# A decoder layer on one core: the first batch's side work gets places and PSUM banks of its own, its loads go over two queues, and the experts' stages run one ahead

## The diff under test

Positions become finer (quarters and halves; the table keeps two lists for each position, one for each half). Batch 0's side work gets a table of its own (`FIRST`) that starts at position -69 where it started at -134, with each job's place written out, and the early jobs of batch 1 in it too. The later batches keep their distances about as they were, moved by fractions to written places (`WHEN`), and the numbers of max chunks at each position are written out for all but the last batch. Side jobs go through seven PSUM banks before position -22, five before -2, and banks 6 and 7 from there on. Batch 0's second half of `qe` buffers lies in the still unused `pr`, so it has two. x, context and weights are loaded from SyncE's queue and ScalarE's queue, the key stack of batch 0 is stored and the position stack loaded from ScalarE's; the pads are zeroed from GpSimd's; the 10.8 us fill of `ks_raw` goes from GpSimd to VectorE. TensorE waits for the three loads that the first products need, and turns the other six weights later. For the experts, TensorE computes the hidden layer of expert e + 1 ahead of the output of e, and one of GpSimd's two steps for the deviation goes to VectorE.

```diff
+    def in_two(j):
+        return [[job[1:] for job in sorted(plan.get(2 * j + i, ()), key=lambda job: job[0])] for i in range(2)]
+
+    def jobs(j):
+        one, two = in_two(j)
+        return one + two
...
+    WHEN = {
+        "ctxT": (11.5, 13, 22, 24),
+        "kp": (13.5, 14.5, 23.5, 25.5),
+        "vp": (55.5, 56.5, 57, 58.75),
+        "qe": (13.5, 15.5, 17.5, 19.5, 22.5, 24, 26, 28.5, 29.5, 35, 35.5, 37.5, 40.5, 42.5, 44.5, 46.5),
+        "sc": (30, 32, 34, 36, 39, 41, 43, 45.5, 48, 50, 52, 54, 57.75, 59.25, 61.25, 63.25),
+        "pt": (33, 35, 37, 39, 42, 44, 46, 48, 51, 53, 55.5, 57.5, 60, 62.5, 64, 66),
+        "pv": (40, 49, 58.25, 67),
+        "so": (50, 68),
+        "xT": (-20.5,),
+        "qk": (-18.5,),
+        "v": (-18,),
+        "soT": (69,),
+        "wp": (70,),
+        "norm1": (71.5,),
+        "x1T": (72,),
+        "cq": (73,),
+        "coT": (2,),
+        "xo": (3,),
+        "norm2": (4,),
+        "x2T": (5.5,),
+        "rl": (6,),
+        "rexp": (8,),
+        "choose": (9,),
+        "cum": (10.5,),
+        "place": (11.75,),
+        "mT": (-9, 4, 17, 30),
+        "co": (26.75, 52.75),
+    }
+
+
+    BESIDE = {"qk": "qksplit", "kp": "ksplit", "sc": "sub", "wp": "dev1", "cq": "qsplit"}
...
+    FIRST = {
+        "xT": (0,),
+        "qk": (0.25,),
+        "wrest": (0.5,),
+        "v": (0.75,),
+        "ctxT": (1, 2, 3, 6),
+        "kp": (2, 3.5, 4.5, 11.5),
+        "vp": (6, 6.5, 7, 7.5),
+        "qe": (8, 9, 10, 11, 12.5, 13.5, 14.5, 15, 15.75, 16.5, 17.75, 18.25, 19.25, 20.25, 21.25, 22),
+        "sc": (14.25, 14.5, 15.5, 16.5, 17.5, 18.5, 19.5, 20.25,
+               21.5, 22.5, 23.5, 24.5, 25.5, 26.5, 27.5, 28.5),
+        "pt": (15, 16, 17, 18, 19, 20, 21, 22, 23, 24, 25, 26, 27, 28, 29, 31),
+        "pv": (18.5, 22.5, 26.5, 31.5),
+        "so": (23.25, 33.5),
+        "soT": (35.5,),
+        "wp": (38,),
+        "norm1": (38.5,),
+        "x1T": (39,),
+        "cq": (40,),
+        "relstore": (11, 12, 14.5, 15.5, 18.5, 19.5, 22.5, 23.5),
+        "biasload": (12.5, 18, 20, 24.5),
+        "xload1": (5,),
+        "cload1": (6,),
+        "xT1": (8,),
+        "qk1": (13.25,),
+        "v1": (13.5,),
+        "sqstore1": (15,),
+        "sqload1": (18, 22, 26, 31),
+        "sqload": (2, 7.5),
+        "kstore": (12,),
+        "onesload": (23.5,),
+        "kload": (15.75,),
+        "qload": (42,),
+    }
+
+    def ahead_of_all(z):
+
+
+        for name, places in FIRST.items():
+
+            b, name1 = (1, name[:-1]) if name[-1] == "1" and name != "norm1" else (0, name)
+            for arg, when in enumerate(places):
+                at(z + when, name1, b, arg)
+                if name1 in BESIDE:
+                    at(z + when, BESIDE[name1], b, arg)
+        at(z + FIRST["qk"][0], "fills", 0)
+        at(z + FIRST["qk"][0], "sqstore", 0)
+        at(z + FIRST["wrest"][0], "skstore", 0)
+        at(z + FIRST["wrest"][0], "eload", 0)
+        at(z + FIRST["cq"][0] + 0.5, "qstore", 0)
+        for g in range(1, NQ):
+            at(-AHEAD + 68 + TT * g, "kload", 0, g)
+            at(-AHEAD + max(79, 69 + TT * g), "qload", 0, g)
+
+    for b in range(B):
+        if b == 0:
+            ahead_of_all(-69)
+        else:
+            ahead(b)
...
+    FIRST_CHUNKS = ((0, 3, 2, 3, 3, 3, 2, 2, 2, 1, 2, 0, 3),
+                    (2, 2, 1, 2, 2, 1, 2, 2, 3, 0, 3, 3, 3),
+                    (3, 0, 2, 2, 2, 3, 2, 2, 3, 1, 2, 2, 2),
+                    (1, 1, 2, 3, 3, 2, 2, 3, 2, 2, 2, 1, 2))
+    CHUNKS = ((0, 3, 2, 3, 1, 3, 2, 3, 3, 0, 3, 0, 3),
+              (1, 2, 1, 3, 2, 1, 1, 2, 3, 1, 3, 3, 3),
+              (1, 2, 2, 1, 3, 0, 2, 3, 3, 2, 3, 2, 2),
+              (1, 1, 2, 3, 3, 2, 2, 3, 2, 2, 2, 1, 2))
...
+            if q < NQ:
+                count = FIRST_CHUNKS[q][i]
+            elif q < NQ * (B - 1):
+                count = CHUNKS[q % NQ][i]
...
-    place_of = {}
+    place_of, used = {}, [0] * 8
     for j in range(J0, J1):
-        for job in plan.get(j, ()):
+        ring = (6, 7, 0, 1, 2, 3, 4) if j < -LEAD else (6, 7, 0, 1, 2) if j < -2 else (6, 7)
+        for job in jobs(j):
             if job[0] in SIDE:
-                place_of[job] = len(place_of)
+                k = ring[len(place_of) % len(ring)]
+                place_of[job] = (k, used[k])
+                used[k] += 1
...
+        qe_of = [[qe[:], qe[:]] for b in range(B)]
...
+        qe_of[0][1] = pr[:, 2:6, :].rearrange("p i s -> p (i s)").rearrange("p (t h s) -> p t h s", t=ST, h=QH)
...
+        first = ob[:].rearrange("p i s -> p (i s)")
...
+                if name == "onesload":
+                    load_ones()
                 if name == "sqstore":
                     for c in range(NP):
                         sp.wait_ge(s_sqp, 4 * b + (1, 3, 4)[c])
                         store_part(b, d_sq, qkp[:, c, 0:S], c, s_sqd)
-                        store_part(b, d_sk, qkp[:, c, S:2 * S], c, s_sqd)
+                        if b:
+                            store_part(b, d_sk, qkp[:, c, S:2 * S], c, s_skd)
...
-            for i, w in enumerate([*w_self, *w_cross]):
-                sp.dma_start(wraw[:, i, :], w).then_inc(s_win, 16)
-            sp.dma_start(wr[:], w_router).then_inc(s_win, 16)
+            load_x(0)
+            sp.dma_start(wraw[:, WQ, :], w_self[WQ]).then_inc(s_win, 16)
             sp.dma_start(posr[:], pos_emb.rearrange("(r p) d -> p r d", p=P)).then_inc(s_win, 16)
+            for i in (WV, WP):
+                sp.dma_start(wraw[:, i, :], w_self[i]).then_inc(s_wrest, 16)
+            load_ctx(0)
+            sp.wait_ge(s_ep, 4)
+            sp.dma_start(d_e, epart[:]).then_inc(s_ed, 16)
             for j in range(J0, J1):
-                for one in plan.get(j, ()):
+                for one in jobs(j):
...
+            act.dma_start(wraw[:, WK, :], w_self[WK]).then_inc(s_win, 16)
+            for i in (XQ, XK, XV, XO):
+                act.dma_start(wraw[:, i, :], w_cross[i - XQ]).then_inc(s_wrest, 16)
+            act.dma_start(wr[:], w_router).then_inc(s_wrest, 16)
+
+            def keep_weights(n, bank, i0, i1):
+                act.wait_ge(s_wt, n)
+                nc.scalar.copy(wT[:, i0:i1, :].rearrange("p w d -> p (w d)"), bank[:, 0:(i1 - i0) * D]
+                               ).then_inc(s_wtc, 1)
+
+            keep_weights(1, banks[0], WQ, WV)
...
+                if name == "wrest":
+                    keep_weights(3, banks[1], WV, XQ)
+                    keep_weights(4, banks[3], XQ, XO + 1)
+                if name == "skstore":
+                    for c in range(NP):
+                        act.wait_ge(s_sqp, (1, 3, 4)[c])
+                        act.dma_start(d_sk[b, :, c].rearrange("d h s -> h d s"), qkp[:, c, S:2 * S]
+                                      ).then_inc(s_skd, 16)
+                if name == "eload":
+                    act.wait_ge(s_ed, 16)
+                    for c in range(NP):
+                        act.dma_start(estack[c:KR:NP, :],
+                                      d_e[:, c].unsqueeze(1).to_broadcast([HD, NP, ST * S])).then_inc(s_est, 16)
...
+                    if b == 0:
+                        bp, gp = 0, g - 2
+                    elif g == 0 and b == 1:
+                        bp, gp = 0, NQ - 2
+                    else:
+                        bp, gp = (b, g - 1) if g else (b - 1, NQ - 1)
+                    if gp >= 0:
+                        act.wait_ge(s_rel[gp % 2][i // 2], 32 * (2 * bp + gp // 2 + 1))
+                    nc.scalar.copy(qe_of[b][g % 2][:, :, i, :],
+                                   bank[:, :].rearrange("p (t s) -> p t s", t=ST)).then_inc(done, 1)
...
-                deviation(mv4[:, e % 2, :, 1], rs4[:, e % 2], s_rs4)
+                nc.gpsimd.tensor_tensor(rs4[:, e % 2], rs4[:, e % 2], minus_half[:, 0:NR], ALU.pow).then_inc(s_rs4, 1)
...
-            transposes(0)
-            for e in range(E):
+            def hidden(e):
                 pe.wait_ge(s_ew[e % NW], 16 * 2 * (e // NW + 1))
                 pe.wait_ge(s_etc, e + 1)
+
+                wait_past(pe, s_ehs, e * (FT // 2))
+                wait_past(pe, s_ehv, e * (FT // 2))
                 for f in range(FT):
                     mm(banks[1 + f][:, 0:CAP], w1s[:, e % NW, f * P:(f + 1) * P], einT[:, e % 2, :]).then_inc(s_eh, 1)
-                if e < E - 1:
-                    transposes(e + 1)
+
+            def output(e):
                 pe.wait_ge(s_ehs, (e + 1) * (FT // 2))
                 pe.wait_ge(s_ehv, (e + 1) * (FT // 2))
...
+            transposes(0)
+            hidden(0)
+            transposes(1)
+            for e in range(E):
+                if e + 1 < E:
+                    hidden(e + 1)
+                if e + 2 < E:
+                    transposes(e + 2)
+                output(e)
 
```

More of the change, by code:

```diff
@@ L1 @@
+import math
 import concourse.bass as bass
@@ L61, in at @@
     def at(j, name, b, arg=0):
-        plan.setdefault(j, []).append((name, b, arg))
-    QE0 = 13
```

(120 more changed lines are left out.)

101 lines of the change are left out of this document (35 added, 66 removed).

## The program it belongs to

```python
def reference(x, ctx, ...):   # x (8, 256, 128), ctx (8, 1601, 128), 16 heads of 8
    x = _layernorm(x + self_attention(x, Wq, Wk, Wv, Wp, pos_emb_k))
    x = _layernorm(x + cross_attention(x, ctx, Wq, Wk, Wv, Wo))
    x = _layernorm(x + experts(x, Wr, W1, W2))
    return x
...
    # self_attention
    att_rel_pos = jnp.einsum('bhsd,pd->bhsp', q, pos_emb_k)
    att_pos = jnp.take_along_axis(att_rel_pos, att_idxs[None, None, :, :].astype(jnp.int32), axis=3)
    attn_val = jnp.einsum('bhsd,bhtd->bhst', q, k) + att_pos
    att = jax.nn.softmax((attn_val + att_pos) * attn_scale, axis=-1)
...
    # cross_attention, 1601 keys
    attn = jax.nn.softmax(scores, axis=-1)
...
    # experts: 8 of them, top 1, cap 320 rows each
    h = jax.nn.relu(jnp.einsum('ecd,edf->ecf', ein, W1))
    eout = jnp.einsum('ecf,efd->ecd', h, W2).reshape(E * cap, D)
    out = (comb * factor[:, None]).reshape(B, S, D)
```

## The kernel as it stood

| what | value |
|---|---|
| time, median of 3 | 1086.35 us (1086.19 to 1087.54) |
| time of the profiled execution | 1085.02 us |
| its span | 1082.9 us |
| PE busy, share of the span | 938.9 us, 87% |
| DVE | 738.9 us, 68% |
| ACT | 679.5 us, 63% |
| POOL | 394.0 us, 36% |
| DMA moved | 148.01 MB, mean 137 GB/s |

### Its profile

How to read it: one execution, slowest core, us unless ns; L and a number is a source line. 1 busy time by engine, 2 the same in 40 slices (tenths; PEclk the granted TensorE clock), 3 DMA queues, 4 the chain that set the end, 5 groups by cost and what they waited for, 6 DMA issues and landing times. The chain is left out here.

```text
span 1082.9 us, 23755 instructions
## 1 busy us (share of the span) xinstructions
PE 938.9 (87%) x8545; PEld 542.9 (50%) x8674; DVE 738.9 (68%) x1932; ACT 679.5 (63%) x1371; POOL 394.0 (36%) x551
## 2 busy tenths in 40 slices
PE   2557568999999999999999999999999999997593
PEld 1234335555655565556555655565556544443372
DVE  6022378677877787778777877788778888882353
ACT  1234335777777777776777778767876766676110
POOL 5445432452245324433443244324432210110155
PEclk9579799999999999999999999999999999999697
DMA  6484773376227632673276327641653111121320
GB/s 198 122 266 147 242 232 105 97 236 202 89 90 227 210 102 90 214 221 103 74 230 207 118 66 227 204 132 58 197 191 100 41 54 42 46 80 35 77 80 17
DMA packets 129751, 148.01 MB, mean 137 GB/s; under 512 B 13154, under 2 KB 115147, under 8 KB 127331
## 3 DMA queue, kind: packets, MB, share of 16 engines
q1 hardware_dynamic: 123555, 141.06, 41.6%
q10 hardware_dynamic: 4800, 3.42, 1.0%
q0 software_dynamic: 1280, 2.01, 0.5%
HBM read 91.28 MB, written 55.00 MB: 135 GB/s over the span
## 5 line engine op out<-in xcount | busy, mean ns | idle before, releaser
L911 DVE TENSOR_REDUCE mx<-bank 128x1 f32<-128x512 f32 x768 | 502.1, 686 | 134.1 <-PE bank L1105 107.0
L777 ACT ACTIVATE pr<-bank 128x512 f32<-128x512 f32 x832 | 469.1, 602 | 186.3 <-PE bank L1105 176.3
L1105 PE MATMUL bank<-qs,ks_raw 128*128 128x256 bf16 x1664 | 309.3, 273 | 14.1 <-issue 7.2
L1105 PE MATMUL bank<-ks_raw,qs 128*128 128x512 bf16 (+1 forms) x895 | 262.5, 330 | 16.2 <-DVE mx L911 12.1
L691 POOL TENSOR_TENSOR zp<-zp,smx 128x512 f32<-128x512 f32 x128 | 132.9, 1039 | 288.2 <-DVE smx L958 288.2
L1105 PE MATMUL bank<-pr,vb 128*9 128x256 f32 x3328 | 221.6, 380 | 1.7
L1105 PEld LDWEIGHTS bank<-qs,ks_raw 128*128 128x128 bf16 x1664 | 155.1, 98 | 107.6 <-ACT pr L777 23.6
L1105 PEld LDWEIGHTS bank<-ks_raw,qs 128*128 128x128 bf16 x1024 | 88.8, 97 | 149.9 <-DVE mx L911 113.8
L958 DVE CUSTOM_DVE_ANT_0 zp<-bank,bias_raw 128x256 f32<-128x256 f32 x256 | 97.8, 419 | 94.8 <-PE bank L1105 63.4
L1105 PEld LDWEIGHTS bank<-pr,vb 128*9 128x9 f32 x3328 | 68.9, 90 | 94.7 <-issue 37.9
L818 ACT ACTIVATE pT<-bank 128x512 f32<-128x512 f32 x128 | 76.8, 600 | 31.5 <-PE bank L1161 31.5
(11 more groups left out here) (181 smaller groups left out, 890.5 us busy)
## 6 DMA issues: line engine op xcount, KB each, us to landing
d_rel<-qe SPq DMA_DIRECT2D x128, 256.0 KB, 3.5
bias_raw<-d_rel SPq DMA_DIRECT2D x64, 512.0 KB, 4.6
ks_raw<-d_k SPq DMA_DIRECT2D x96, 300.8 KB
d_k<-kp SPq DMA_DIRECT2D x24, 401.0 KB, 5.2
ctxs<-in_ctx_dram SPq DMA_DIRECT2D x8, 768.0 KB, 5.3
sq<-d_sq SPq DMA_DIRECT2D x32, 144.0 KB
sk<-d_sk SPq DMA_DIRECT2D x96, 48.0 KB
qs<-d_q SPq DMA_DIRECT2D x32, 144.0 KB
```

Of the source, the lines that this page charges most:

```text
L777: nc.scalar.activation(pr[:, n % NPR, :], b_sc[n % 3][:, :], ACT.Exp, scale=SCALE).then_inc(s_ex, 1)
L911: nc.vector.tensor_reduce(mx4[:, h, st, c % NFC:c % NFC + 1], bank[:, 0:CH], AX, ALU.max).then_inc(s_mr, 1)
L1105: return nc.tensor.matmul(dst, lhsT, rhs, start=start, stop=stop, skip_group_check=shared)
```

## Measured

Faster: a run takes 3.2% less time than it did.

| what | before | after |
|---|---|---|
| time, median | 1086.64 us (4 runs) | 1051.2 us (1049.61 to 1053.71, 4 runs) |
| ratio, 95% interval | 1 | 0.9679 (0.9667 to 0.9690) |
| span of the profiled execution | 1082.9 us | 1049.3 us |
| first probability, start | 167.1 us | 150.7 us |
| last probability, start | 993.3 us | 959.2 us |

The kernel is 3.2% faster. Of the 33.6 us between the two spans, 16.4 lie before the first probability, 17.7 in the backbone, and the last part, with the experts, gave nothing (0.5 us longer).

The account below looks back on a forecast made before the run. Prediction: TensorE's own work bounds the backbone and experts; ahead of them no engine is full and jobs wait on one another. 30 + 3 + 3 + 4 + 1 = 41 us off 1086 gives 1045, shaded to 1048, between 1032 and 1068.

Parts of the forecast that it names:

- The room is ahead of the backbone: Before the first probability at 167.1 us: no engine is full, so most of the 41 us gain was expected there.
- 3 for the start: Start of the kernel: TensorE needs only three loads instead of waiting for ten and the kept weights; 3 us off.
- 30 for the stretch up to the split of batch 0's cross queries: From 20 to 116 us: dense places, seven banks and two buffers shorten 96 us to 66, 30 less.
- 3 for the rest: From 116 to 167 us: DMA already at 0.77 and batch 1 carried as well, so only 3 us off.
- PE's busy share risen from 0.58 to about 0.85: From 20 to 116 us: TensorE's busy share was to rise this far, making the stretch 66 us, 30 less.
- 3 us added at its end for the DMA engines: Sum shaded from 1045 to 1048 us, since stores and bias loads, packed into less time, meet the same DMA engines.
- Seven banks and two buffers attack just that: From 20 to 116 us: with dense places they relieve jobs waiting through two banks, one `qe` and one queue; 30 us together.
- Moved places can only fill part of the 37 us that it idles: Backbone from 167 us on: TensorE busy 792.6 of 830 us with its own work, so only 4 us gained.
- The experts give 1: Experts' stretch: TensorE busy 42.1 of 44 us, so running one ahead gives at most 2 us; 1 us counted.
- The other side: Backbone: batch 1's self attention late, TensorE waits 1.3 us at each of 32 groups, prologue unshortened; about 1128 us; slower 0.03.

## Afterwards

### Why the prediction was right on the time and wrong on where it comes from

The forecast was 1048 us, in a range of 1032 to 1068; the measured time is 1051.2 us, 35.4 us faster. The largest cause of the measured gain is the written table of max chunks together with the places of the later batches that fit it. With both put back to what they were, behind the new prologue (what runs ahead of the backbone), the kernel took 1073.2 us: 22.0 of the 35.4 us were gone. The second is the ring of seven banks for the side jobs ahead of the backbone: with two banks the kernel took 1058.5 us, 7.3 us more. About 6 us are left. The first relative score of batch 0 is copied at 28.8 us for 34.1, 5.3 us earlier, which is of that size; that the new order of the loads makes it was read from the traces. Neither that order nor batch 0's new table was taken back by itself, and whether the parts add up was not tried.

**"The room is ahead of the backbone": right as to the sign, twice too large.** The forecast put 36 us there: 3 for the start, 30 for the stretch up to the split of batch 0's cross queries, 3 for the rest. The first probability came 16.4 us earlier, at 150.7 us for 167.1: 11.5 of them up to that split (104.2 us for 115.7) and 4.9 behind it. The step that failed is "PE's busy share risen from 0.58 to about 0.85". It is 0.59 after: 49.3 of 84 us. No engine was full, and that was read as room that denser places would fill. Yet batch 0's 32 score products with bias took 42.0 us for 43.2, hardly less; they start 10.4 us earlier, at 45.9 us for 56.3, which is the larger part of what was won there. Two things that hold the stretch, as the runs show, had no term in the sum, apart from 3 us added at its end for the DMA engines:

- The round trip of the relative scores through DRAM. For each group of four heads they are stored, land, are loaded skewed as bias, and only then can VectorE add them; in the kernel after VectorE waits 27.1 us for these loads, in four waits, one before each group of batch 0. With half of these bytes left out for batch 0, 4.2 MB less, the kernel took 1043.3 us, 7.9 less.
- TensorE walks its table in order. The third group's relative scores stood behind transposes that need the first group's bias: TensorE's waits for what such transposes turn are 24.1 us, the longest 9.7. With these scores and the fourth group's moved up in the table by two to five positions, with the last of the second group's and their stores and loads, the kernel took 1044.2 us, 7.0 less. So a list of 69 positions for one of 134 is not a shorter time by itself; where no backbone stands beside a job, its position is only its rank.

**"Seven banks and two buffers attack just that": half right.** The banks gave 7.3 us, in the new table: with two banks batch 0's 32 score products with bias took 49.4 us, where the kernel before needed 43.2 with two. So seven banks win back what the new table loses with two; what they would give with the old table was not tried. The second buffer gave nothing: with one buffer the kernel took 1050.2 us. The Trainium skill, Perfetto Trace Analysis, section Matmul Optimizations, asks that all eight PSUM banks be used so that instructions can overlap. In the prologue this case agrees, with those 7.3 us. In the backbone, where two banks serve the side jobs in both kernels, no run here tried more.

**"Moved places can only fill part of the 37 us that it idles", 4 us: four times too small.** From the first to the last probability the kernel takes 808.5 us for 826.2, 17.7 less; with old places and counts it is 826.6 again. The step that failed is reading 792.6 busy of 830 us as TensorE's own work; the 4 us had no row behind them. Over four batches the kernel before took 439.4 us and TensorE was shown busy 422.8 of them, so 16.6 idle; the kernel after does the same work, 4192 weight loads, in 426.8 and is shown busy 416.5. Of the 12.6 us won, only half came out of the idle time shown, and the other half out of what was shown as work. In the view of matmul waits VectorE's reductions cost 2.3 us. In the view of weight loads the same reductions cost 46.4 us in 116 waits, about 0.4 us each, hidden for the most part under the tails of matmuls shown with 273 ns while they start about 110 ns apart. Max chunks have two banks, a reduction takes 686 ns and a chunk's product is shown with 330, so a chunk that comes too soon behind two others has to wait for a bank; that this is what the new counts ease is argued, and three banks were not tried. The written counts differ little from the computed ones: worked out from the two kernels' tables, for batches 1 to 5 they differ at 12 of a batch's 52 positions, by one chunk each. With the places, they brought these waits down to 31.8 us in 80. The Trainium skill, Trainium Kernel Development and Optimization, section Performance Expectations, says that matmul busy time tells badly how close a kernel is to its limit, since matmuls are pipelined, and that the busy share of weight loads tells more. This case agrees with the first: matmuls showed 96% busy before and 98% after, for the same work in 12.6 us less. Weight loads were busy 248.7 of 439.4 us, 57%, before, and 249.2 of 426.8 us, 58%, after.

**Places and counts belong together.** The new places with computed counts took 1073.7 us, the old places with written counts 1060.5, both old 1073.2, both new 1051.2. The places alone are worth nothing (0.5 us slower, less than the runs spread), the counts alone 12.7 us, the places on top of the counts 9.3 (11.0 and 10.6 by the ratios to the kernel before, so neither step is shown to be the larger). The waits of weight loads for the reductions over four batches order the kernels as the time of those batches does: 46.4 us of waits and 439.6 us with both old, 44.7 and 438.7 with computed counts, 36.9 and 433.6 with old places and written counts, 31.8 and 426.8 with both new. That the places help since they leave VectorE free at the right moments is argued from these waits and not shown by itself.

**"The experts give 1": nothing came.** From the last probability to the end it takes 90.1 us for 89.6. TensorE is busy 43.6 of 45 us in the experts' stretch, so running ahead had next to nothing to fill, as the forecast had argued; behind it stand 17 us in which only VectorE and GpSimd work on what came last.

**The other side did not come.** The forecast's strongest case against, batch 1's side jobs late and TensorE waiting at each group, would have shown in batches longer than 109.8 us; they are 106.7. The sum came out near by luck: one term was too large by 20 us and another too small by 14.

### What to carry to other kernels

Read stalls of a TensorE-bound stage from the waits of its weight loads and from the time of one period of the loop, not from the busy share of matmuls: 96% busy left 3% to be won. Where several engines walk one table in order, ask of a sparse stretch which chain of waits orders its steps (here store, load, product, for each group) before a dense schedule is credited with filling it. And tune how often a two-bank producer runs together with what its consumer does beside it: here the one alone was worth about 12 us, the other alone nothing, and both together 22.

### What the runs showed of the hardware that was not expected

The trace leaves out some matmul records, and that alone moves the shown busy time: with old places and counts behind the new prologue four batches show 4193 matmuls and 429.8 us busy in 439.6 us, where the kernel before shows 4125 and 422.8 in 439.4. So part of the 37 us of idle time that the forecast reckoned with was missing records: that stretch shows 7763 matmuls beside 7887 weight loads. The first probability of one and the same table also moves by some microseconds from one execution to the next: with one buffer for the relative scores the profiled execution had it at 147.4 us, and nothing in that edit should make it earlier than 150.7. A difference of a few microseconds there between two single traces is therefore rough, that of 5.9 us behind the old places and counts too.
